# A fused last norm, own loads and stores of the joint attention, and a new order of DVE's duties in an early-fusion transformer on one Trainium2 core

**Profile.** The page is one execution under the profiler, slowest core; times in us unless marked ns, Lnnn a source line. Parts: engine busy times, 40 slices in busy tenths (PEclk is TensorE's granted clock), DMA queues, the critical chain, the costliest instruction groups (busy, mean ns, idle before and its releaser), DMA issues. The chain is left out here.

```text
span 5211.0 us, 98262 instructions
## 1 busy us (share of the span) xinstructions
PE 4009.8 (77%) x31045; PEld 2928.0 (56%) x31045; DVE 3553.8 (68%) x11340; ACT 2044.0 (39%) x4899; POOL 2362.2 (45%) x2960
## 2 busy tenths in 40 slices
PE   8588888888888606888847797869999999973660
PEld 8466666666666503444434796546666666652550
DVE  3777777777777656777746434768888888875332
ACT  1366666666666504556535464311111111100220
POOL 2333333333333212222217566626666666657547
PEclk9799999999999857889978898979999999985785
DMA  6222232222222122222251222220000000021332
GB/s 205 80 77 74 72 85 71 78 76 77 79 72 77 34 74 60 63 67 60 64 172 52 68 71 63 74 68 5 4 5 4 5 4 5 4 61 56 104 106 77
DMA packets 378455, 332.93 MB, mean 64 GB/s; under 512 B 149377, under 2 KB 326993, under 8 KB 375393
## 3 DMA queue, kind: packets, MB, share of 16 engines
q1 hardware_dynamic: 355489, 284.65, 19.7%
q0 software_dynamic: 20224, 41.00, 2.7%
q10 hardware_dynamic: 2240, 1.05, 0.1%
HBM read 208.37 MB, written 116.52 MB: 62 GB/s over the span
## 5 line engine op out<-in xcount | busy, mean ns | idle before, releaser
L1742 PE MATMUL dil_ps<-dil_AT,dil_spread 128*128 128x274 f32 (+9 forms) x2496 | 706.6, 395 | 45.8 <-DVE dil_AV L1905 42.5
L615 DVE TENSOR_REDUCE vit_Mx<-vit_ps 128x2 f32<-128x394 f32 x1024 | 553.4, 564 | 133.4 <-PE vit_ps L358 95.6
L1804 POOL TENSOR_TENSOR dil_AV<-dil_AV 128x548 f32<-128x548 f32 (+8 forms) x288 | 402.4, 1397 | 464.3 <-DVE dil_AV L1905 459.8
L490 ACT ACTIVATE vit_PR<-vit_ps 128x394 f32<-128x394 f32 x1024 | 493.3, 497 | 297.3 <-PE vit_ps L371 245.0
L533 POOL CAST vit_parts<-vit_qk 128x197 bf16<-128x197 f32 x256 | 83.0, 355 | 1075.8 <-ACTq L482 1046.6
L1742 PEld LDWEIGHTS dil_ps<-dil_AT,dil_spread 128*128 128x128 f32 x2496 | 427.3, 191 | 251.5 <-issue 132.0
L1905 DVE TENSOR_TENSOR dil_AV<-dil_ps,dil_vpad 128x274 f32<-128x274 f32 (+9 forms) x1248 | 473.9, 410 | 120.0 <-PE dil_ps L1742 104.7
L1873 DVE TENSOR_TENSOR dil_PR<-dil_q,dil_kpad 128x1096 f32<-128x1096 f32 (+5 forms) x416 | 460.8, 1127 | 3.5 <-ACT dil_kpad L1771 3.1
L358 PE MATMUL vit_ps<-vit_KS,vit_QS 96*128 96x197 bf16 x2048 | 360.3, 260 | 102.2 <-DVE vit_Mx L615 72.7
L615 DVE TENSOR_REDUCE att_Mx<-att_ps 128x1 f32<-128x274 f32 x768 | 317.5, 439 | 141.6 <-PE att_ps L358 122.6
L941 POOL DMA_INDIRECT moe_zs<-moe_Z,moe_slot x276 | 266.0, 964 | 242.5 <-DVE moe_slot L1303 159.3
(11 more groups left out here) (325 smaller groups left out, 9361.9 us busy)
## 6 DMA issues: line engine op xcount, KB each, us to landing
vit_scr<-vit_parts SPq DMA_DIRECT2D x128, 295.5 KB, 3.8
emb_XI<-in_x SPq DMA_DIRECT2D x16, 1182.0 KB, 8.8
vit_QS<-vit_scr SPq DMA_DIRECT2D x128, 147.8 KB, 2.6
vit_KS<-vit_scr SPq DMA_DIRECT2D x128, 147.8 KB, 2.7
att_scr<-att_parts SPq DMA_DIRECT2D x32, 411.0 KB, 3.9
vit_QS<-vit_scr SPq DMA_DIRECT2D x128, 98.5 KB, 2.5
vit_KS<-vit_scr SPq DMA_DIRECT2D x128, 98.5 KB, 2.5
moe_xs<-moe_zs SPq DMA_DIRECT2D x152, 64.0 KB, 1.8
```

The source lines that it names most:

```text
L490: e.activation(PR[:, i % SLOTS, :], SB[b][:, 0:JW], ACT.Exp, scale=HD ** -0.5)\
L615: e.tensor_reduce(Mx[:, g, ts[0]:ts[-1] + 1, h], SB[b][:, 0:JW].rearrange("p (t k) -> p t k", k=T), AX.X, ALU.max).then_inc(sfree[b], 1)
L1742: e.matmul(BB[j % BBS][:, c:T], spread[:, FOUR * gr + slot, :], AT[:, g % 2, s, c:T], start=True, stop=True).then_inc(b_ready, 1)
L1804: e.tensor_tensor(pairs[:, :, 0, c:T], pairs[:, :, 0, c:T], pairs[:, :, 1, c:T], ALU.add)\
```

**Timings so far.**

| what | us |
|---|---|
| median of 3 runs (5224.16 to 5227.99) | 5225.93 |
| the profiled execution | 5212.87 |
| its span in the trace | 5211.0 |
| busy in the span: PE / DVE / ACT / POOL | 4009.8 / 3553.8 / 2044.0 / 2362.2 |
| one period of the image transformer (from 1264.35 to 1313.45 us) | 49.1 |
| PE / DVE / ACT / POOL busy in that period | 41.0 / 38.3 / 33.1 / 18.6 |
| rsqrt chain of the last norm (from 1807.82 to 1810.04 us) | 2.2 |

**Reference program.**

```python
h = patches(x) @ conv_w + conv_b, class token, pos_embed          # (32, 197, 128)
for i in range(4):                                                # image transformer, 8 heads of 16
    h = h + attention(layernorm(h) * ln1_w[i] + ln1_b[i]) @ proj_w[i] + proj_b[i]
    y = layernorm(h) * ln2_w[i] + ln2_b[i]
    h = h + gelu(y @ fc1_w[i] + fc1_b[i]) @ fc2_w[i] + fc2_b[i]
h = layernorm(h) * norm_w + norm_b                                # the last norm
h = concatenate([h, text_embedding(x_txt)], axis=1)               # (32, 274, 128)
h = h + attention(layernorm(h)) @ w_agg + b_agg                   # the joint attention
h = h + mixture_of_experts_16(layernorm(h))
h = h + dilated_attention(layernorm(h))
h = h + mixture_of_experts_8(h)
```

**Patch.** The last norm becomes three events of `attention_phase` for the rounds of the last layer: `statsD` (DVE), `zD` (ACT scales and shifts, POOL multiplies by the weight and adds the bias), and `storeD` (SyncE). The joint attention gets `source` and `result`: its SyncE queue issues 8 x 3 loads of four images each ahead of the weights, and stores each image two ticks after its projection. In the image transformer `statsA`, `z2`, `fc2`, `o`, `oT`, `proj`, `statsC` and `rsqrt` move to other ticks. `final_norm_phase` and `move_phase` are gone.

```diff
-                put(r - PER + 2 + 2 * g, "statsA", k, g, 0)
+                put(r - 2 * PER + (21, 23, 30, 31)[g] if wide else r - PER + 2 + 2 * g, "statsA", k, g, 0)
...
-                    put(r - PER + (17, 18, 20, 23, 25, 26, 28, 31)[2 * g + t] if wide else at - PER + 19, "z", k, g, t)
+                    put(r - PER + (19, 20, 23, 25, 27, 28, 31, 33)[2 * g + t] if wide else at - PER + 19, "z", k, g, t)
...
-                put(end + 2, "o", k, g, 0)
-                put(end + 5, "oT", k, g, 0)
-                put(end + 8, "proj", k, g, 0)
+                put(end + 3, "o", k, g, 0)
+                put(end + 6, "oT", k, g, 0)
+                put(end + 9, "proj", k, g, 0)
                 if mlp:
-                    c = r + LAST_STATS
-                    put(end + 10, "statsC", k, g, 0)
-                    put(c + 4 + 3 * g, "z2", k, g, 0)
-                    put(c + 19 + g, "y2T", k, g, 0)
+                    put(end + 12, "statsC", k, g, 0)
+                    put(r + 2 * PER + (20, 22, 28, 30)[g], "z2", k, g, 0)
+                    put(r + 2 * PER + 32 + g, "y2T", k, g, 0)
                     put(r + FIRST_ST + J + PER + g, "fc1", k, g, 0)
-                    put(r + FIRST_ST + J + PER + 5 + 2 * g, "fc2", k, g, 0)
-        for k in range(N + 3):
-            put((k - 1) * PER + 14, "rsqrt", k, 0, 0)
+                    put(r + 3 * PER + (6, 8, 10, 14)[g], "fc2", k, g, 0)
+                    if k >= N - rounds:
+                        put(r + 3 * PER + 9 + 2 * g, "statsD", k, g, 0)
+                        put(r + 3 * PER + 19 + 4 * g, "zD", k, g, 0)
+                        put(r + 3 * PER + 22 + 4 * g, "storeD", k, g, 0)
+                else:
+                    put(end + 10, "store", k, g, 0)
+        for k in range(N + 5):
+            put((k - 1) * PER + 16, "rsqrt", k, 0, 0)
...
             def _(e):
                 e.dma_start(mask[:, :], mask_in).then_inc(ready, 16)
...
+                for x in range(len(x_in)):
+                    for t in range(nt):
+                        e.dma_start(H[:, 4 * x:4 * x + 4, t, :],
+                                    source[4 * x:4 * x + 4, geo.start[t]:geo.start[t] + P, :]
+                                    .rearrange("b p c -> p b c")).then_inc(x_in[x], 16)
                 for l in range(LW):
                     for dst, src in weight_loads(l):
                         e.dma_start(dst, src).then_inc(weights_in[l], 16)
...
+                    if ev in ("store", "storeD"):
+                        if ev == "store":
+                            b, n = use["proj", k, g, 0]
+                            e.wait_ge(gfree[b], n + 1)
+                            rows = image(k, g)
+                        else:
+                            e.wait_ge(n_done, u - (N - rounds) * G + 1)
+                            rows = NR[:, g, :, :]
+                        for t in range(nt):
+                            o = geo.own[t]
+                            e.dma_start(result[k % rounds * G + g, geo.start[t] + o:geo.start[t] + P, :],
+                                        rows[o:P, t, :]).then_inc(stored[g], 16)
...
+                    if ev == "zD":
+                        e.wait_ge(rs_ready, k + 5)
+                        if k > N - rounds:
+                            e.wait_ge(stored[g], 16 * nt * (k - N + rounds))
+                        for t in range(nt):
+                            at = (2 * G + g) * nt + t
+                            a = e.activation(NR[:, g, t, :], image(k, g)[:, t, :], ACT.Identity, scale=rs[:, at:at + 1],
+                                             bias=nm[:, at:at + 1])
+                        a.then_inc(n_ready, 1)
...
+                    if ev == "zD":
+                        done = u - (N - rounds) * G + 1
+                        e.wait_ge(ready, 32)
+                        e.wait_ge(n_ready, done)
+                        e.tensor_tensor(NR[:, g, :, :], NR[:, g, :, :], Wn[:, 0:1, :].to_broadcast([P, nt, P]),
+                                        ALU.mult).then_inc(n_scaled, 1)
+                        e.wait_ge(n_scaled, done)
+                        e.tensor_tensor(NR[:, g, :, :], NR[:, g, :, :], Wn[:, 1:2, :].to_broadcast([P, nt, P]),
+                                        ALU.add).then_inc(n_done, 1)
...
+                    if ev == "statsD":
+                        b, n = use["fc2", k, g, 0]
+                        e.wait_ge(gfree[b], n + 1)
+                        statistics(image(k, g), (2 * G + g) * nt, 2)
                     if ev == "statsA":
+                        if x_in:
+                            e.wait_ge(x_in[(k * G + g) // 4], 16 * nt)
                         statistics(image(k, g), A + g * nt, 0)
                     if ev == "rsqrt":
                         n0 = A if 0 <= k < N else C
                         n1 = 2 * G * nt if mlp and 0 <= k - 3 < N else G * nt
+                        if mlp and k - 4 >= N - rounds:
+                            n1 = 3 * G * nt
+                            n0 = 2 * G * nt if k - 3 >= N else n0
+                            if k - 4 > N - rounds:
+                                e.wait_ge(n_ready, (k - 4 - N + rounds) * G)
...
-            final_norm_phase(nc, H, hA, d["norm_wb"])
+                            result=hA.rearrange("(b t) c -> b t c", b=BATCH), norm=d["norm_wb"])
...
-            move_phase(nc, "in0", H, Geometry(TOKENS), hA, False)
...
-            move_phase(nc, "out0", H, Geometry(TOKENS), hB, True)
+                            source=hA.rearrange("(b t) c -> b t c", b=BATCH),
+                            result=hB.rearrange("(b t) c -> b t c", b=BATCH))
```

More of the change, by code:

```diff
@@ L68, in chain, with attention_phase @@
     return linked, count
-def attention_phase(nc, tag, H, tokens, group, layers, w, ident, identb, mask_in):
+def attention_phase(nc, tag, H, tokens, group, layers, w, ident, identb, mask_in, source=None, result=None, norm=None):
     geo = Geometry(tokens)
@@ L91, in attention_phase @@
     FIRST_ST = PER + (4 if wide else 14)
-    LAST_STATS = FIRST_ST + J + PV_LAG + 10
-    assert not mlp or 2 * PER + 14 > LAST_STATS
+    LAST_STATS = FIRST_ST + J + PV_LAG + 12
+    assert not mlp or 2 * PER + 16 > LAST_STATS
     def order_of():
@@ L198, in attention_phase @@
             hid = sb("hid", [P, G, 2, T])
[L200 to L205, removed]
+            Wn = sb("Wn", [P, 2, P])
+            NR = sb("NR", [P, G, nt, P])
+        st6 = sb("st6", [P, 3 * nt, 6])
+        mv = sb("mv", [P, 3 * G * nt, 2])
+        var = sb("var", [P, 3 * G * nt])
+        rs = sb("rs", [P, 3 * G * nt])
+        nm = sb("nm", [P, 3 * G * nt])
+        tmp = sb("tmp", [P, 3 * G * nt])
         banks = [ctx.enter_context(nc.psum_tensor(f"{tag}_ps{i}", [P, 512], F32)) for i in range(8)]
@@ L242, in attention_phase @@
         prepared = signal("prepared")
+        x_in = [signal(f"x_in{x}") for x in range(BATCH // 4 if source is not None else 0)]
+        n_ready = signal("n_ready")
+        n_scaled = signal("n_scaled")
+        n_done = signal("n_done")
+        stored = [signal(f"stored{g}") for g in range(G)]
         def weight_loads(l):
@@ L281, in _ @@
                 e.dma_start(mask[:, :], mask_in).then_inc(ready, 16)
+                if norm is not None:
+                    e.dma_start(Wn[:, :, :], norm.rearrange("(o a) b -> o (a b)", o=1).to_broadcast([P, 2 * P]))\
+                        .then_inc(ready, 16)
+                for x in range(len(x_in)):
[3 more added lines that the diff above has]
+                                    .rearrange("b p c -> p b c")).then_inc(x_in[x], 16)
                 for l in range(LW):
@@ L315, in _ @@
                                 .then_inc(m_stacked[g], 16)
+                for g in range(G):
+                    e.wait_ge(stored[g], 16 * nt * rounds)
             @block.tensor
@@ L568, in _ @@
                 linked(e.memset(table[:, :], 0.0))
-                e.wait_ge(ready, 16)
+                e.wait_ge(ready, 32 if norm is not None else 16)
                 for b in range(2):
@@ L2076, in embed_phase @@
         sems.finish()
[L2079 to L2150, removed]
@@ L2153, in move_phase @@
[L2153 to L2168, removed]
@@ L2198, in build @@
                             dict(qkv=d["vit_qkv"], proj=d["vit_proj"], cols=d["vit_cols"], rows=d["vit_rows"],
-                                 bvm=d["vit_bvm"], fc1=d["vit_fc1"], fc2=d["vit_fc2"]), ident, identb, d["mask_image"])
-            final_norm_phase(nc, H, hA, d["norm_wb"])
+                                 bvm=d["vit_bvm"], fc1=d["vit_fc1"], fc2=d["vit_fc2"]), ident, identb, d["mask_image"],
+                            result=hA.rearrange("(b t) c -> b t c", b=BATCH), norm=d["norm_wb"])
         with nc.sbuf_tensor("H3", [P, BATCH, 3, P], F32) as H:
-            move_phase(nc, "in0", H, Geometry(TOKENS), hA, False)
             attention_phase(nc, "att", H, TOKENS, 2, 1,
@@ L2205, in build @@
```

(5 more changed lines are left out.)

**Predicted.** The prediction took three serial phases and the image transformer's 32 periods, where PE waits on DVE, as what acts. From 5226 us it took 132 and 38 and added 8, giving 5064, say 5062 us, range 5000 to 5112.

**Effect.**

| | before | after |
|---|---|---|
| median of 4 runs each, us | 5225.05 (5217.70 to 5227.99) | 5148.69 (5141.46 to 5154.43) |
| the profiled execution, us (its span) | 5212.87 (5211.0) | 5151.69 (5149.9) |
| busy PE / DVE in 600 to 1000 us, us | 341.30 / 303.90 | 326.08 / 321.90 |

The gain is real, but 87 us short of the prediction and outside its range; at 1.5% it is also under the 2% from which a kernel is called faster here.

A forecast was written before the change was run, and what follows sets the result against it.

The forecast's parts named there:

- The serial phases: Around the image transformer's final norm and the joint attention's loads and stores: savings of 101, 16 and 15 us, sum 132.
- a fuller drain: Before the image transformer's last add: the pipeline drains fuller than before, adding 3 us, counted against the last norm's saving.
- spreading DVE's duties saves 1.2 us a period: Image transformer's 32 periods: about one DVE duty per tick shortens PE's waits, 1.2 us a period, 38 us in all.
- the sum: Whole kernel: 5226 - 132 - 38 + 8 = 5064 us, with no term for the joint attention's periods.
- Its extra work and drain: Image transformer's last layer: extra DVE, ACT and GpSimd work gives back some 8 us, the fuller drain 3 us.
- The rival named in the prediction: Each period: delayed row maxima or SyncE's queue behind store waits add 4.8 us, ending about 5245 us; slower 0.03.

**Why the prediction was wrong.**

The main cause: the new tick order was forecast to gain 38 us, and it costs 44 to 48. With the fusion kept and all ticks put back the kernel takes 5100.7 us against 5148.7. Two single moves carry all of it: with only `z2` (the scaling before the MLP) of the image transformer and `rsqrt` (the chain of small operations that makes the norms' reciprocal roots) of the joint attention put back, it takes 5063.4 us in a single run, 85 less than the change. That is also 37 less than with all ticks put back, so the moves that stayed gain.

- **The serial phases held.** Forecast were savings of 104 us for the last norm (without 3 us for a fuller drain), 16 for the joint attention's own loads and 15 for its stores; 107.5, 18.0 and 17.3 came. In the new start PE's 42.13 us wait ends with the weights of the projection, which are queued behind H, as was said.
- **The step that failed: spreading DVE's duties saves 1.2 us a period.** It cost 1.35 (50.05 → 51.40 in layers 0 to 2). The prediction counted DVE's duties per tick and kept their durations of before, but these depend on what GpSimd does at that moment. The follow-ups of the row maxima (128x16 casts and adds on SBUF) now fall inside GpSimd's split and bias adds, though they weren't moved themselves: DVE gets to them earlier (one cast starts 0.6 us before the end of the bias add, where it had started 1.9 us behind it). One cast takes 174 → 360 ns in the mean and up to 660, the 128x128 scaling of `z2` 383 → 518; DVE is busy 41.4 us a period (321.90 / 400 x 51.40) where it was 38.0. PE's waits for row maxima went from 18.6 to 39.5 us in 400, and its idle time from 7.3 to 9.5 us a period. With GpSimd's work cut to 16 columns the new order runs at 47.76 and the old at 50.00: the spreading by itself is worth 2.2 us a period, and the collisions take 3.6 back. Even the 2.2 did not come as forecast, by shorter waits: PE idled 7.2 us a period in both of these kernels, and its busy time fell from 42.8 to 40.5 us, at a granted clock of 0.93 in the old order and 0.98 in the new. Half of the 3.6 goes with the move of `z2`: with it alone at its old ticks the period is 49.59. The clock isn't the reason for the loss: PE's granted clock in 600 to 1000 us rose from 0.93 before to 0.97 after, near the upper of its two levels (2.4 GHz) in both. The Trainium skill's page "SBUF — State Buffer", section "Who interferes with whom", says that VectorE's casts, scalings and operations with two SBUF inputs can contend with GpSimd for a shared pair of ports, and that whoever comes first holds it for the whole instruction. The trace agrees: the 0.66 us cast ends 0.03 us after GpSimd's bias add, and of 31 such casts the 16 that began while a GpSimd operation ran took 533 ns in the mean, the other 15 took 175.
- **What the sum left out: the joint attention.** It was taken as unchanged, but `rsqrt` stands on a line that both transformers share, and so do `o`, `oT` and `proj`. The attention took 30.5 us longer (40.96 → 42.91 a period). With `rsqrt` as the only one of these put back it is 40.11. The chain of twelve small dependent operations (2.4 us) had run under PE's 2.97 us product of weights and values; two ticks later it stands between row maxima, and PE waits 1.93 us for it. Of the 2.8 us between 42.91 and 40.11 only 1.3 are longer idle time of PE. The other 1.5 are slower work: behind the wait the granted clock was at 0.50, the lower of its two levels (1.2 GHz), for 6.8 us, and over twelve periods PE was busy 35.0 us a period at a granted clock of 0.87, against 33.5 at 0.92 with `rsqrt` back. The later `o`, `oT` and `proj` gain 0.9 to 1.5 us a period, too little to cover it. Stores inside the loop were a rival; moved behind it, they left 43.44, and with the old ticks and the stores inside it is 41.02.
- **A term too small: the last layer.** Its extra work and drain were put at 8 + 3 us; some 22 came, and 26 with the fusion kept and all ticks put back, so the fused norm itself costs it. The norm's GpSimd operations aren't the cause (cut to 16 columns, the last layer still took 54.18 us a period). DVE is busy 44.7 us a period there and 40.9 in layers 0 to 2, but what its extra statistics cost by themselves wasn't measured, so this part stays open.
- **The rival named in the prediction** (the new order delays row maxima) was right in kind, at 1.35 us a period in place of 4.8. Its other half, a SyncE queue held up by the stores, did not show in the joint attention: with the stores inside its loop and all ticks put back its period was 41.02, against 40.96 before.

**What to carry to other kernels.**

An instruction's duration in a profile belongs to the place where it ran: before moving DVE's casts, scalings and two-input operations on SBUF to other ticks, lay GpSimd's intervals beside the new places, and watch what arrives there earlier without being moved. A chain of small dependent operations belongs under the longest product of the other engine, and it's worth finding out which product hides it before it is moved. Here a wait of 1.9 us cost 2.8, since PE also ran at a lower granted clock; so read PE's busy time beside its waits. If a line of the schedule serves two phases, price the move in both.

**What the runs showed of the hardware.**

When DVE and GpSimd met on SBUF, DVE paid in the collisions shown here: GpSimd's bias add kept its 0.73 us, while DVE's cast went from 0.17 to 0.66 us. DVE's statistics on SBUF did not pay (279 → 278 ns), though 58 of 126 began while a GpSimd operation ran. The profile shows the loss as busy time and not as a wait: DVE's busy time rose by 18 us in 400 with slightly fewer instructions (1047 → 1039).
